# Last layer of a four-layer convolution network: its picture rows, residual and stores in four parts each, the constant row loaded where it changes

## The edit

`x` (two transfers of 384 KB a slab) is loaded in four parts of 8 patch columns each, at four moments: part 0 when all channel matmuls that read the tile are done (where all of it was queued before), part 1 after three groups of convolution part 0, parts 2 and 3 after one and three groups of convolution part 1. The constant row (8 KB, twice) is loaded for slabs 0, 32, 33 and 65 alone. The store of the slab before is issued in four parts of 96 KB for each side, the first at once and the others after one, two and three groups of convolution part 2. The four residual transfers (192 KB each) are issued one by one during the channel groups of the next slab. The bytes of `x`, stores and residual are the same. Waits on `x` count the smaller transfers.

```diff
--- before.py
+++ after.py
@@ -2110,6 +2110,8 @@
     EDGE = 10 * C
     LANE = 32
     GROUPS = PX // 4
+    PARTS = 4
+    ONES = (0, BANDS - 1, BANDS, N - 1)
     with nc.cleanup_on_exit(), ExitStack() as ctx:
         def sb(name, shape):
             return ctx.enter_context(nc.sbuf_tensor(f"l3_{name}", shape, F32))
@@ -2140,7 +2142,7 @@
         TURN_SLOTS = ((1, 0), (3, 0), (0, 3))
         consts, prep, wy_done, wy_out, cleared = (sem(n) for n in ("consts", "prep", "wy_done", "wy_out", "cleared"))
         d_in = [sem(f"d_in{j}") for j in range(3)]
-        x_loaded, res_loaded, stored = sem("x_loaded"), sem("res_loaded"), sem("stored")
+        x_loaded, res_loaded, stored, ones_in = sem("x_loaded"), sem("res_loaded"), sem("stored"), sem("ones_in")
         edge_in = [sem("edge_in0"), sem("edge_in1")]
         a_done, a_out, b_done, b_out = sem("a_done"), sem("a_out"), sem("b_done"), sem("b_out")
         t_done, t_out, p_done, f_out = sem("t_done"), sem("t_out"), sem("p_done"), sem("f_out")
@@ -2177,17 +2179,21 @@
             for dst, src in ((win, "l3_win"), (wout[:], "l3_wout")):
                 sp.dma_start(dst, D[src]).then_inc(consts, 16)
 
-            def load_x(q, ty, n, first):
-                if not first:
-                    sp.wait_ge(a_done, n * AB - (AB - YR))
-                    sp.wait_ge(b_done, n * AB - (AB - YR))
+            def load_x(n, k):
+
+                ty, q = n % BANDS, n // BANDS
+                tiles = slice(k * TX // PARTS, (k + 1) * TX // PARTS)
                 for s in range(2):
                     at = B * NBLK if ty == BANDS - 1 else ty + (q + 2 * s) * NBLK
-                    src = D["x3p"][bass.ds(at + 2, 1)]
-                    sp.dma_start(x[s * HI:s * HI + C].rearrange("p t x -> p (t x)"), src.rearrange("a c n -> (a c) n"))\
-                      .then_inc(x_loaded, 16)
+                    src = D["x3p"][at + 2].rearrange("c (t x) -> c t x", x=PX)
+                    sp.dma_start(x[s * HI:s * HI + C, tiles], src[:, tiles]).then_inc(x_loaded, 16)
+
+            def load_ones(n):
+
+                ty = n % BANDS
+                for s in range(2):
                     sp.dma_start(x[s * HI + C:s * HI + C + 1].rearrange("p t x -> p (t x)"), D["k_ones3"][bass.ds(ty, 1), :])\
-                      .then_inc(x_loaded, 16)
+                      .then_inc(ones_in, 16)
 
             def move_edges(n, j):
 
@@ -2203,20 +2209,19 @@
                     sp.dma_start(edge[dst, u % 2, side, :],
                                  turn[src, u % 2, column].rearrange("p y g i -> p (y g i)")).then_inc(edge_in[u % 2], 16)
 
-            def store(n):
-                sp.wait_ge(f_out, n * 4 + 4)
+            def store(n, m):
+                sp.wait_ge(f_out, n * 4 + m + 1)
                 for side in range(2):
-                    sp.dma_start(D["out"][n, side], out[side * HI:side * HI + C].rearrange("p y s w -> p (y s w)"))\
-                      .then_inc(stored, 16)
-
-            def load_residual(q, ty, n, first):
-                if not first:
-                    sp.wait_ge(stored, n * 32)
-                for s in range(2):
-                    for side in range(2):
-                        src = D["x3"][q + 2 * s, :, ty * 8 + 4 * side:ty * 8 + 4 * side + 4, 1:W + 1]
-                        sp.dma_start(out[side * HI:side * HI + C, :, s, :], src).then_inc(res_loaded, 16)
-            load_x(0, 0, 0, True)
+                    sp.dma_start(D["out"][n, side].rearrange("c (y n) -> c y n", y=4)[:, m],
+                                 out[side * HI:side * HI + C, m].rearrange("p s w -> p (s w)")).then_inc(stored, 16)
+
+            def load_residual(q, ty, s, side):
+
+                src = D["x3"][q + 2 * s, :, ty * 8 + 4 * side:ty * 8 + 4 * side + 4, 1:W + 1]
+                sp.dma_start(out[side * HI:side * HI + C, :, s, :], src).then_inc(res_loaded, 16)
+            load_ones(0)
+            for k in range(PARTS):
+                load_x(0, k)
             for j in range(3):
                 if j > 0:
                     sp.wait_ge(d_in[j - 1], 16)
@@ -2225,22 +2230,42 @@
 
             def slab(q, ty, n, first, last):
                 if not last:
-                    load_x(*((1, 0) if q == 0 and ty == BANDS - 1 else (q, ty + 1)), n + 1, False)
+                    sp.wait_ge(a_done, n * AB + YR)
+                    sp.wait_ge(b_done, n * AB + YR)
+                    if n + 1 in ONES:
+                        load_ones(n + 1)
+                    load_x(n + 1, 0)
+                    sp.wait_ge(a_done, conv_at(n, 0, 3))
+                    load_x(n + 1, 1)
                 move_edges(n, 0)
+                if not last:
+                    for k in range(2, PARTS):
+                        sp.wait_ge(a_done, conv_at(n, 1, 2 * k - 3))
+                        load_x(n + 1, k)
                 move_edges(n, 1)
+                for m in range(4):
+                    if not first:
+                        if m > 0:
+                            sp.wait_ge(a_done, conv_at(n, 2, m))
+                        store(n - 1, m)
+                move_edges(n, 2)
                 if not first:
-                    store(n - 1)
-                move_edges(n, 2)
-                load_residual(q, ty, n, first)
+                    sp.wait_ge(stored, n * 128)
+                for k in range(4):
+                    if not last:
+                        sp.wait_ge(a_done, (n + 1) * AB + 3 * k + 2)
+                    load_residual(q, ty, k // 2, k % 2)
             slabs(slab)
-            store(N - 1)
-            sp.wait_ge(stored, N * 32)
+            for m in range(4):
+                store(N - 1, m)
+            sp.wait_ge(stored, N * 128)
 
         @block.tensor
         def _(pe):
             def channels(q, n, first):
 
-                pe.wait_ge(x_loaded, n * 64 + 64)
+                pe.wait_ge(x_loaded, (n + 1) * 2 * PARTS * 16)
+                pe.wait_ge(ones_in, 32 * len([k for k in ONES if k <= n]))
                 for g, size in enumerate(SIZES):
                     before = n * AB + g - 3 if g >= 4 else conv_at(n - 1, 2, g + 2)
                     if g >= 4 or not first:
```

## The program it belongs to

```python
# x: (4, 48, 256, 256) float32; groups of 3 channels normed, then the last layer, then the residual
def _L3_conv_ref(x, w_in, w_dw, fft_mask, w_out):
    y = jnp.einsum('oc,bchw->bohw', w_in, x)            # 48 -> 288 channels
    ...
    f = jnp.fft.rfft2(yp) * fft_mask[None]              # on 8x8 patches
    yp = jnp.fft.irfft2(f, s=(P, P))
    ...
    y = lax.conv_general_dilated(y, w_dw, window_strides=(1, 1), padding=((1, 1), (1, 1)), dimension_numbers=('NCHW', 'OIHW', 'NCHW'), feature_group_count=C2)
    x1, x2 = jnp.split(y, 2, axis=1)
    g = jax.nn.gelu(x1, approximate=False) * x2
    return jnp.einsum('oc,bchw->bohw', w_out, g)
...
x = x + _L3_conv_ref(_gn(x), L3_conv_w_in, L3_conv_w_dw, L3_conv_fft_mask, L3_conv_w_out)
```

## The kernel as it stood

| what | value |
|---|---|
| time, median of 3 runs | 12194.6 us (12163.93 to 12206.02) |
| profiled execution: its own time | 12186.19 us |
| its span | 12184.1 us |
| TensorE busy over the span | 94% |
| last layer, from 10000 us to the end (2184 us): TensorE matmul busy | 1860.49 us |
| the same stretch: VectorE, ScalarE, GpSimd busy | 1314.20, 1400.33, 950.61 us |
| the same stretch: DMA share, rate, granted clock of TensorE | 0.40, 95 GB/s, 0.95 |

### One profiled run, no edit

One profiled execution on the slowest core, in us unless ns is written; L12 is line 12 of the kernel. 1 busy time (PEld: TensorE's weight loads), 2 busy tenths in 40 slices (PEclk: granted clock), 3 DMA queues, 4 the chain that ended last, 5 costly groups with the idle time before them and its releaser, 6 DMA issues. The chain is left out here.

```text
span 12184.1 us, 377334 instructions
## 1 busy us (share of the span) xinstructions
PE 11485.7 (94%) x157286; PEld 8059.9 (66%) x157286; DVE 7073.4 (58%) x16108; ACT 5169.6 (42%) x10670; POOL 4924.0 (40%) x4166
## 2 busy tenths in 40 slices
PE   8999999899979999899999999999999888888888
PEld 7877444399977777555555555555555777777776
DVE  0000355544435544688888888888887665566655
ACT  0000111143433333355555555555554666666666
POOL 0000222211430045566666666666665444444444
PEclk9999999999989999899999999999999999999999
DMA  4333466695894489766666666666665443344433
GB/s 141 132 131 133 126 159 157 151 169 102 149 169 150 135 211 231 115 88 88 88 88 89 88 88 89 88 88 88 88 88 78 109 101 92 92 100 96 99 91 91
DMA packets 2340706, 1418.36 MB, mean 116 GB/s; under 512 B 1877404, under 2 KB 2250395, under 8 KB 2253487
## 3 DMA queue, kind: packets, MB, share of 16 engines
q1 hardware_dynamic: 2064428, 1296.69, 53.7%
q10 hardware_dynamic: 275072, 105.14, 3.7%
HBM read 648.90 MB, written 450.45 MB: 90 GB/s over the span
## 5 line engine op out<-in xcount | busy, mean ns | idle before, releaser
L1795 PE MATMUL l_m<-l_wa,l_pix 128*128 128x288 f32 x8192 | 2210.6, 413 | 2.7 <-DVE l_wb L1977 2.7
L1795 PEld LDWEIGHTS l_m<-l_wa,l_pix 128*128 128x128 f32 x8192 | 1475.1, 190 | 688.4 <-issue 361.5
L1651 POOL TENSOR_TENSOR l_qkv<-l_qkv,l_copies 128x576 f32<-128x576 f32 x1024 | 1437.0, 1403 | 629.2 <-DVE l_qkv L1988 618.4
L1641 POOL TENSOR_TENSOR l_pix<-l_raw 128x516 f32<-128x516 f32 x1024 | 1217.1, 1189 | 1043.5 <-DVE l_t L2025 1018.2
L1476 PE MATMUL l1h_ps<-l1h_ring,l1h_w 96*96 96x256 f32 x6120 | 1327.2, 379 | 63.6 <-ACT l1h_ring L1418 60.0
L1476 PEld LDWEIGHTS l1h_ps<-l1h_ring,l1h_w 96*96 96x96 f32 x6120 | 999.1, 163 | 391.6 <-issue 60.2
L1509 DVE SCALAR_TENSOR_TENSOR l1h_ring<-l1h_ps,l1h_bias,l1h_columns 96x256 f32<-96x256 f32 x1020 | 671.1, 658 | 677.3 <-PE l1h_ps L1476 671.6
L509 PE MATMUL l0a_rows<-l0a_x 128*49 128x245 f32 x8144 | 1043.8, 371 | 0.0
L870 PE MATMUL l0b_bank<-l0b_x,l0b_w 49*64 49x512 f32 x9216 | 1001.1, 593 | 4.4 <-DVE l0b_w L896 4.4
L1890 ACT ACTIVATE l_ks<-l_f 94x384 f32<-94x384 f32 x1024 | 498.7, 487 | 838.6 <-PE l_f L1810 838.6
L1810 PE MATMUL l_f<-l_qkv,l_a 64*94 64x384 f32 x4096 | 835.0, 483 | 1.6 <-POOL l_qkv L1651 1.5
(11 more groups left out here) (272 smaller groups left out, 22221.3 us busy)
## 6 DMA issues: line engine op xcount, KB each, us to landing
l0a_x<-x_px_dram SPq DMA_DIRECT2D x128, 1176.0 KB, 5.1
l_edge<-l_turn SPq DMA_DIRECT2D x396, 236.2 KB
l0b_x<-x_in_dram SPq DMA_DIRECT2D x128, 493.8 KB
l_raw<-l_raw SPq DMA_DIRECT2D x128, 483.6 KB, 7.3
l_raw<-x_dram SPq DMA_DIRECT2D x1270, 48.0 KB, 3.6
l_x<-x3p_dram SPq DMA_DIRECT2D x132, 384.0 KB
l_out<-x_dram SPq DMA_DIRECT2D x264, 192.0 KB, 4.4
out_dram<-l_out SPq DMA_DIRECT2D x132, 384.0 KB, 4.5
```

The source lines that it names most:

```text
L1641: nc.gpsimd.tensor_tensor(pix[:, n % 2, i, half * HALF:(half + 1) * HALF].rearrange("p (r w) -> p r w", w=PW), in0, in1, op).then_inc(pix_ ...
L1651: nc.gpsimd.tensor_tensor(q, q, copies[:, g % 2, 1:2, :].broadcast_to([128, 2, OUTC]), ALU.add)\
L1795: last = nc.tensor.matmul(bank[i][:, 0:OUTC], pix[:, k, i, first:first + 128], wa[:, b, i, :], start=True, stop=(i in (1, 2)))
```

## On the chip

Faster: a run takes 1.8% less time than it did.

The changed kernel took 11969.68 us (median of 4 runs, 11961.74 to 11979.0) against 12189.86 us for the kernel before: a ratio of 0.982, 95% interval 0.9806 to 0.9835, some 220 us less. The profiled execution has a span of 11959.9 us.

What follows compares the result with a forecast made beforehand. The prediction took TensorE in the last layer to be held partly by instruction fetches late behind data bursts. From 12195 us it took 165 us gained and added 30 us of cost, near 12060 us, range 11930 to 12200.

Steps and rivals of the forecast that it cites:

- The place of the loss: Last layer: TensorE's "issue" pauses, about 8.3 us a slab or 550 us over 66 slabs, inferred to be late instruction fetches.
- What removes it: Last layer's picture rows and residual: bursts cut from 768 KB to 192 KB and spread, so instruction fetches wait less.
- The size: Of the last layer's 8.3 us of "issue" a slab, 2 to 3 us were expected to go: 130 to 200 us.
- The cost: Row part 1, queued ahead of the edge transfer on the chain, may delay it up to half a microsecond: 0 to 35 us.
- The strongest way to the other side: Pauses aren't fetches behind bursts, or persist behind small transfers; added transfers cost 1 us a slab: 12260 us; slower, chance 0.12.

## Afterwards

### Why the prediction was right in its direction and short in its size

**Main cause.** TensorE stood still in the last layer because its instruction packets, 16 KB each over the same DMA engines as the data, seldom started before transfers with rows of 8 KB had drained. The change cuts the picture rows and the stores into pieces with rows of 2 KB, and the fetches get in between. The kernel before with nothing but such pieces, all issued at the old moments, took 11968.6 us; the changed kernel took 11969.68 and the kernel before 12189.86. The sum of pauses over 1 us (neither a matmul nor a weight load) ahead of the convolution and the channels fell from 276 to 33 us over the layer. Not all of it was won: the pauses ahead of the transposes, where TensorE waits for VectorE's gate and for banks to be read, rose from 31 to 84 us.

**The place of the loss: right.** The forecast took the "issue" time in the chain, 8.3 us a slab, for late instruction fetches behind bursts of data. Of the 137 pauses over 1 us in the layer, 122 stand ahead of the convolution or the channels, and all 122 end 2.1 to 3.3 us after an instruction packet began.

**What removes it: wrong.** The forecast said that bursts cut to 192 KB and spread over the slab would let the fetches in, that is, that the bytes queued at once count. With the eight row transfers issued at once the kernel took 11965.74 us, as fast as spread; with the residual's 768 KB issued together it took 11977.75 us, within the uncertainty the same. What counts for the most part is the row of 8 KB: with small transfers of 128 KB that kept it, all at once, the kernel took 12082.52 us. That the cut into parts also changes the length of the contiguous row, from 8 KB to 2 KB, stands in the diff, and the forecast didn't draw on it.

**The size: too small.** 2 to 3 us a slab were expected, 130 to 200 us; the layer fell by 216 us, 3.3 us a slab. Both terms behind that were off. The 8.3 us of "issue" a slab, 550 us in all, were taken from one stretch of the chain of waits; over the whole layer TensorE stood still for 400 us, and 276 of them, 4.2 us a slab, were the pauses behind instruction packets. Of these, on the other hand, not a quarter to a third went but 243 us, nearly nine tenths. Picture rows alone are worth 166 us (12132.78 us with them whole) and the stores another 62 (12034.07 us with them whole); the forecast named rows and residual as the bursts and gave the stores, which have rows of 8 KB too, no term. It also left out the granted clock: behind a pause of 5 us TensorE worked at half of it for 4 us more. The layer spent 270 us at 0.50 before and 60 us after, its mean went from 0.95 to 0.99, and the program's matmuls were busy for 77.5 us less. Of the layer's 216 us, TensorE standing still made up 142 (400 us before, 258 after); its matmuls and weight loads, the same in number, took 74 us less (2342 and 2268 us), which goes with the clock. The first part alone lies within the 130 to 200 us that were expected; the clock carries the sum past it.

**The cost: there was none to see.** Up to 35 us were set down for row transfers queued just ahead of the edge transfer on the chain. Spread so, GpSimd waited for edges 622.6 us in 159 times, 3.9 us each, against 552.4 us in 145 times, 3.8 us each, before; that is 0.1 us a wait, and the kernel that spreads nothing ends at the same time (11968.6 us). The constant row, too, is without effect within what can be measured: that kernel loads it in every slab.

**The strongest way to the other side** was that the pauses are no fetches, or come as often behind small transfers, with 12260 us. The 122 pauses behind instruction packets, and the kernel before with small pieces alone at 11968.6 us, exclude it.

The Trainium skill, page "DMA: Bandwidth & Descriptors", section "Queues, rings and completion order", states that a DMA engine changes from one queue to another only at the end of a packet, which typically holds 9 to 17 descriptors. The traces agree in kind: the two row transfers have 96 rows of 8 KB, six for each of 16 engines if they are dealt evenly (an estimate, 96 / 16), and in 46 slabs 32 fetches started 5 to 6 us after the rows' first issue, just behind the start of the last of these rows (at 4.95 us, median); with four times as many rows of a quarter the size they start in between. The number of rows alone doesn't settle it: the same six rows of 8 KB for each engine, in six transfers, let 23 fetches start in the first 5 us of 48 slabs, where two transfers let 8 start in 47. What a packet is in that sense no run here shows.

**Open:** the three small transfers for each side with rows of 8 KB were 52 us faster than one of 384 KB with the same rows. Whether that is the transfer's size, the number of issues or how the rows fall on the engines wasn't separated.

### What to carry to other kernels

Where TensorE pauses with "issue" and nothing that it waits for, look for the instruction queue's packets: if they start only where a data transfer has drained, the transfer's rows may be too long for it, however early the transfer was issued. Try shorter contiguous rows in the same place first (here 2 KB for 8 KB, worth 1.8%); moving and spreading transfers, which takes more waits, came to nothing here. When a change cuts a transfer, ask which sizes it alters: the bytes in flight, the transfer, and the row.

### What the runs showed of the hardware

- Counted over the packets of 1900 us of the layer, one of 8 KB took 625 ns (median) in the kernel before, one of 2 KB 86 ns in the kernel after, one of 16 KB of instructions 1139 ns and 1152 ns. Four packets of 2 KB are 344 ns, so that shorter rows cost the engines nothing in that count; the DMA share of the layer even fell from 0.40 to 0.38 while the rate rose from 96 to 104 GB/s. The Trainium skill, page "DMA: Bandwidth & Descriptors", advises in the section "Rules for kernel authors" to make single transfers of 1 MiB or more for bandwidth. Here transfers of 96 KB served the kernel better than those of 384 KB (11969.68 against 12189.86 us): it was held by the instruction packets and not by bandwidth, and the measurement decides.
- Ahead of the convolution and the channels TensorE starts again 2.1 to 3.3 us after the start of the instruction packet, though the packet itself takes some 0.9 to 1.8 us. What fills the rest no row shows.
- The granted clock of the layer follows the pauses ahead of the convolution and the channels: 0.951 with 276 us of them, 0.957 with 191, 0.975 with 94, 0.988 with 33. In a pause of 5 us it fell from 1.00 to 0.50 after 2.4 us and stayed there for 4 us after TensorE had started again.
